# FP4 weights scaled and turned by diagonal matmuls, and head terms added by a tree

## The diff under test

Codes are now unpacked in nine units of up to four row tiles, in a layout whose four planes lie in runs of 16 words. GpSimd builds diagonal matrices of the scales. TensorE multiplies a block of codes by a diagonal matrix, which turns and scales it into PSUM; ScalarE copies the high part out, TensorE takes it off in the accumulator with a multiple of the identity, and ScalarE copies the low part. There are 17 chunks, two for each head of the first group, and the last two after it. The low part of the products is always VectorE's, GpSimd's products wait for an earlier convolution, and the maximum of the scales is found with two transposes. The eight terms of a head are added by three `tensor_tensor` additions. The order of channels within a block of 128 changes with it, as does the order of some steps on each engine.

```diff
             def sum_terms(n, s):
 
                 dve.wait_ge(conv_used, n + 1)
-                V.tensor_reduce(aT[:, :, s * HC:(s + 1) * HC], z[:, :, :].rearrange("p l (t c) -> p l c t", t=8),
-                                AX.X, ALU.add).then_inc(head_summed, 1)
+                H4, H2, H1 = 4 * HC, 2 * HC, HC
+                link(V.tensor_tensor(z[:, :, 0:H4], z[:, :, 0:H4], z[:, :, H4:2 * H4], ALU.add))
+                link(V.tensor_tensor(z[:, :, 0:H2], z[:, :, 0:H2], z[:, :, H2:2 * H2], ALU.add))
+                V.tensor_tensor(aT[:, :, s * HC:(s + 1) * HC], z[:, :, 0:H1], z[:, :, H1:2 * H1], ALU.add)\
+                    .then_inc(head_summed, 1)
...
+            def scale_diagonals(dst, src, order):
+
+                nc.gpsimd.affine_select(out=dst, in_=src, compare_op=ALU.is_equal, fill=0.0, base=0, pattern=order,
+                                        channel_multiplier=1).then_inc(diag_made, 1)
+
+            def gate_up_diagonals(c):
+
+                for k in range(4):
+                    for t in range(2):
+                        at = k * OT + 2 * c + t
+                        scale_diagonals(diag_gu[:, c, k, t, :].rearrange("p (j m) -> p j m", j=4),
+                                        over(sc[:, at:at + 1], [0, 4], [0, 32]), [[-1, 4], [-4, 32]])
+
+            def down_diagonals(p):
+
+                at = 4 * OT + 4 * p
+                for t in (0, 2):
+                    scale_diagonals(diag_d[:, p, t:t + 2, :], over(sc[:, at + t:at + t + 1], [1, 2], [0, P]),
+                                    [[0, 2], [-1, P]])
...
+            pool.wait_ge(scales_ready, 1)
+            for c in range(4):
+                gate_up_diagonals(c)
             pool.wait_ge(ctx_placed, 4)
             head(0, 0)
-            pool.wait_ge(scales_ready, 1)
-            scale_weights(0)
             head(1, 1)
...
+            for s in range(2, HG):
+                pool.wait_ge(conv_done, s - 1)
+                head(s, s)
+                if s + 4 < GU_CH:
+                    gate_up_diagonals(s + 4)
+                else:
+                    for p in range(3 * (s + 4 - GU_CH), 3 * (s + 5 - GU_CH)):
+                        down_diagonals(p)
...
-            def unpack(c):
+            def unpack(u):
...
+                n, src = unit_words(u)
+                code = codes[u % 2][:, 0:4 * n]
+                sign = signs[:, 0:4 * n]
+
+                def plane(v, j):
+                    v = v.rearrange("p (b j w) -> p b j w", j=4, w=16)[:, :, j, :]
+                    return v if u < GU_UNITS else v.rearrange("p (t q) w -> p t q w", t=NT)
...
                 for j in range(4):
                     shift = 9 - 4 * j
                     op = ALU.logical_shift_left if shift > 0 else ALU.logical_shift_right
-                    V.tensor_scalar(c32[:, j, :], src, abs(shift), 0x0E000E00, op, ALU.bitwise_and)
-                    last = V.tensor_scalar(sign[:, j, :], src, 12 - 4 * j, -0x7FFF8000,
+                    V.tensor_scalar(plane(code, j), src, abs(shift), 0x0E000E00, op, ALU.bitwise_and)
+                    last = V.tensor_scalar(plane(sign, j), src, 12 - 4 * j, -0x7FFF8000,
                                            ALU.logical_shift_left, ALU.bitwise_and)
                 link(last)
-                V.tensor_tensor(c32, c32, sign, ALU.bitwise_or).then_inc(codes_ready, 1)
+                V.tensor_tensor(code, code, sign, ALU.bitwise_or).then_inc(codes_ready, 1)
...
             for s in range(HG):
                 terms(s, s, 0)
-                if s == 1:
-                    split_low(2, 0)
-                unpack(BEFORE + s)
                 sum_terms(s, s)
-            dve.wait_ge(down_in, 16)
-            for c in range(BEFORE + HG, EARLY):
-                unpack(c)
+                if s + 1 == GU_UNITS:
+                    dve.wait_ge(down_in, 16)
+                unpack(s + 1)
+                if s + 2 < HG:
+                    split_low(s + 2, s % 2)
             post(0, first_slot)
-            unpack(EARLY)
...
+            def weights_high(c):
+
+                act.wait_ge(w_scaled, c + 1)
+                S.activation(placed_at(c, 0), pair_of_banks(c), ACT.Copy, scale=weight_factor(c)).then_inc(w_high, 1)
+
+            def weights_low(c):
+
+                act.wait_ge(w_rest, c + 1)
+                S.activation(placed_at(c, 1), pair_of_banks(c), ACT.Copy, scale=weight_factor(c)).then_inc(w_low, 1)
...
+            def scale_weights(c):
+
+                pe.wait_ge(codes_ready, unit_of(c) + 1)
+                pe.wait_ge(diag_made, 8 * (c + 1) if c < GU_CH else 8 * GU_CH + 2 * min(2 * (c - GU_CH) + 2, IT))
+                if c >= 2:
+                    pe.wait_ge(w_low, c - 1)
+                for i, at, code, by in blocks_of(c):
+                    last = T.matmul(psF[:, 2 * (c % 2) + i, at * P:(at + 1) * P], code, by, start=at == 0,
+                                    stop=False, skip_group_check=True)
+                last.then_inc(w_scaled, 1)
+
+            def take_high_off(c):
...
+                pe.wait_ge(w_high, c + 1)
+                minus = takeoff[:, 0 if c < GU_CH else 1, :]
+                high = placed_at(c, 0)
+                n = min(2, IT - 2 * (c - GU_CH)) if c >= GU_CH else 2
+                for i in range(n):
+                    rhs = high[:, 2 * i:2 * i + 2, :] if c < GU_CH else high[:, i, :]
+                    last = T.matmul(psF[:, 2 * (c % 2) + i, :], minus, rhs, start=False, stop=True,
+                                    skip_group_check=True)
+                last.then_inc(w_rest, 1)
+
+            def weights(c):
+
+                scale_weights(c)
+                if c:
+                    take_high_off(c - 1)
...
-            convolve(0, 0, 0)
-            turn_weights(0)
-            for s in range(1, HG):
+            for s in range(HG):
                 convolve(s, s, 0)
-                if s == 1:
-                    turn_weights(1)
-                turn_weights(BEFORE - 2 + s)
-            turn_weights(BEFORE - 2 + HG)
+                if s:
+                    weights(2 * s - 1)
+                weights(2 * s)
+            for c in range(NCH - 2, NCH):
+                weights(c)
+            take_high_off(NCH - 1)
             turn_back(0)
-            for c in range(BEFORE - 1 + HG, EARLY):
-                turn_weights(c)
             turn_split(0)
```

More of the change, by code:

```diff
@@ L17 @@
 F16 = mybir.dt.float16
+BF16 = mybir.dt.bfloat16
 I32 = mybir.dt.int32
@@ L31 @@
 CODE_BITS = 14
+W_SCALE = 2.0 ** (CODE_BITS + W_BITS)
 H_BITS = 10
@@ L168, in xattn_ffn @@
         scales_turned = sem("scales_turned")
-        scale_max = sem("scale_max")
-        scale_all = sem("scale_all")
         scales_ready = sem("scales_ready")
+        spread_made = sem("spread_made")
+        spread_turned = sem("spread_turned")
+        powers_ready = sem("powers_ready")
+        takeoff_made = sem("takeoff_made")
         constants_ready = sem("constants_ready")
+        diag_made = sem("diag_made")
         codes_ready = sem("codes_ready")
[L174 to L177, removed]
+        w_scaled = sem("w_scaled")
+        w_high = sem("w_high")
+        w_rest = sem("w_rest")
+        w_low = sem("w_low")
         bank_left = sem("bank_left")
@@ L209, in xattn_ffn @@
         pool_link = sem("pool_link")
[L212 to L244, removed]
+        NCH = 17
@@ new lines, in xattn_ffn, with unit_words, unit_of @@
+        GU_CH = 11
+        def unit_words(u):
+            if u < GU_UNITS:
+                n = min(4, OT - 4 * u)
+                return n * WG, packed_gu[:, 4 * u:4 * u + n, :].rearrange("p t (k w) -> p (t k) w", w=16)
+            n = min(4, IT - 4 * (u - GU_UNITS))
+            at = 16 * 4 * (u - GU_UNITS)
+            return NT * 16 * n, packed_d[:, :, at:at + 16 * n].rearrange("p t (q w) -> p t q w", w=16)
+        def unit_of(c):
+            return c // 2 if c < GU_CH else GU_UNITS + (c - GU_CH) // 2
@@ new lines, in blocks_of @@
+        def blocks_of(c):
+            u = unit_of(c)
+            code = codes[u % 2].bitcast(F16)
+            out = []
+            if c < GU_CH:
+                for k in range(4):
+                    for t in range(2):
+                        at = ((2 * (c % 2) + t) * 4 + k) * P
+                        out.append((k // 2, 2 * (k % 2) + t, code[:, at:at + P], diag_gu[:, c, k, t, :]))
+                return out
+            first = 2 * (c - GU_CH)
+            n = min(4, IT - 4 * (u - GU_UNITS))
+            for p in range(first, min(first + 2, IT)):
+                for t in range(4):
+                    at = (t * n + p - 4 * (u - GU_UNITS)) * P
+                    out.append((p - first, t, code[:, at:at + P], diag_d[:, p, t, :]))
+            return out
@@ new lines, in placed_at, with pair_of_banks @@
+        def placed_at(c, part):
+            if c < GU_CH:
+                return wgu[:, part, :, 2 * c * P:2 * (c + 1) * P]
+            first = 2 * (c - GU_CH)
```

(183 more changed lines are left out.)

112 lines of the change are left out of this document (34 added, 78 removed).

## The program it belongs to

```python
# attention part: k = v = ctx, q = layernorm(x), 32 heads of 8 channels
kv = einsum('bhil,bhjl->bijhl', k, v)
y = irfft(rfft(kv, n=2*L) * rfft(ssm_kernel, n=2*L), n=2*L)[..., :L]
out = y + kv * D
x = x + einsum('bijhl,bhil->bjhl', out, q)
# feed-forward part, I = 1408
w_gu = _FP4_LUT[nibbles(gate_up_packed)] * scales      # (2816, 512)
w_down = _FP4_LUT[nibbles(down_packed)] * scales       # (512, 1408)
gate, up = split(layernorm(x) @ w_gu.T)
y = (silu(gate) * up) @ w_down.T
x = x + y / sqrt(mean(y*y) + EPS)
```

## Where the time went without the edit

| what | value |
|---|---|
| median time of 3 runs | 641.25 us (640.9 to 641.61) |
| time of the profiled execution | 642.39 us |
| span of the profiled execution | 640.6 us |
| TensorE busy | 536.8 us (84%) |
| VectorE busy | 507.1 us (79%) |
| ScalarE busy | 239.0 us (37%) |
| GpSimd busy | 180.5 us (28%) |
| chain that ended last | TensorE 58%, VectorE 23%, issue 8%, ScalarE 4%, GpSimd 3%, DMA 3% |

### Its profile

How to read it: one execution, slowest core, us unless ns; L and a number is a source line. 1 busy time by engine, 2 the same in 40 slices (tenths; PEclk the granted TensorE clock), 3 DMA queues, 4 the chain that set the end, 5 groups by cost and what they waited for, 6 DMA issues and landing times.

```text
span 640.6 us, 8647 instructions
## 1 busy us (share of the span) xinstructions
PE 536.8 (84%) x3130; PEld 307.2 (48%) x3130; DVE 507.1 (79%) x917; ACT 239.0 (37%) x399; POOL 180.5 (28%) x117
## 2 busy tenths in 40 slices
PE   0645535632989999998899999998999999999995
PEld 0434324432555665554456655544556655444442
DVE  6999999999988988595799996958999969322222
ACT  2523554564683432125532312345232215222200
POOL 1573456334158774000233310003323100000000
PEclk9767787775899999999999999999999999999998
DMA  8200103000301010005211000051111001100001
GB/s 184 60 17 16 31 20 83 1 1 1 99 1 34 18 33 17 1 1 164 68 34 29 22 16 1 0 180 49 33 33 33 0 0 34 34 0 2 0 17 49
DMA packets 19498, 22.67 MB, mean 35 GB/s; under 512 B 4554, under 2 KB 13258, under 8 KB 19466
## 3 DMA queue, kind: packets, MB, share of 16 engines
q1 hardware_dynamic: 17162, 18.06, 10.6%
q10 hardware_dynamic: 2304, 4.20, 2.3%
HBM read 17.97 MB, written 4.28 MB: 35 GB/s over the span
## 4 chain that ended last, share of the span: by engine, by line
PE 58%; DVE 23%; issue 8%; ACT 4%; POOL 3%; DMA 3%; SPq 1%; ACTq 0%; DVEq 0%; POOLq 0%
PE psF L1010 27%; PE psF L1022 16%; PE psA L967 13%; DVE aT L526 4%; DVE xlT L606 4%; DVE hT L605 4%; DMA ct<-in_ctx_dram 3%; DVE hT L609 2%; DVE z L512 2%; POOL hT L360 1%; DVE small L451 1%; PE psA L986 1%; SPq L257 1%; PE psA L976 1%; ACT cn L752 1%
## 5 line engine op out<-in xcount | busy, mean ns | idle before, releaser
L1010 PE MATMUL psF<-xlT,wgu 128*128 128x512 f16 x1056 | 234.0, 380 | 0.0
L967 PE MATMUL psA<-kv,toe 128*128 128x288 f16 x960 | 143.7, 315 | 48.0 <-DVE z L519 33.4
L1010 PEld LDWEIGHTS psF<-xlT,wgu 128*128 128x128 f16 x1056 | 103.5, 98 | 119.6 <-issue 0.8
L967 PEld LDWEIGHTS psA<-kv,toe 128*128 128x128 f16 x960 | 101.4, 107 | 88.6 <-issue 48.9
L325 POOL TENSOR_TENSOR prod<-kT 128x1024 f32<-128x1024 f32 x32 | 76.8, 2399 | 224.3 <-ACT kT L734 129.8
L526 DVE TENSOR_REDUCE aT<-z 128x256 f32<-128x2048 f32 x32 | 118.7, 3708 | 0.3
L1022 PE MATMUL psF<-wd,hT 128*128 128x512 f16 x528 | 115.6, 379 | 0.0
L1022 PEld LDWEIGHTS psF<-wd,hT 128*128 128x128 f16 x528 | 51.5, 98 | 60.9
L734 ACT ACTIVATE hT<-sg 128x512 f16<-128x512 f32 x44 | 27.8, 631 | 94.8 <-DVE sg L616 94.8
L616 DVE SCALAR_TENSOR_TENSOR sg<-psF,cst,sg 128x512 f32<-128x512 f32 x44 | 32.7, 742 | 35.0 <-PE psF L1010 30.2
L734 ACT ACTIVATE kv<-prod 128x1152 f16<-128x1152 f32 x32 | 37.1, 1161 | 52.2 <-POOL prod L328 52.2
(11 more groups left out here) (114 smaller groups left out, 471.5 us busy)
## 6 DMA issues: line engine op xcount, KB each, us to landing
toe<-toe_scratch SPq DMA_DIRECT2D x32, 256.0 KB, 3.1
ct<-in_ctx_dram SPq DMA_DIRECT2D x16, 256.0 KB, 4.4
xt<-in_x_dram SPq DMA_DIRECT2D x16, 256.0 KB, 5.0
out_dram<-xt ACTq DMA_DIRECT2D x16, 256.0 KB, 2.9
xlT<-_ffn_gate_up_packed_dram SPq DMA_DIRECT2D x1, 704.0 KB, 9.1
packed_d<-n_L_ffn_down_packed_dram SPq DMA_DIRECT2D x1, 352.0 KB, 7.2
toe_scratch<-aT SPq DMA_DIRECT2D x1, 80.0 KB, 5.6
aT<-_L_xattn_ssm_kernel_dram SPq DMA_DIRECT2D x1, 64.0 KB, 1.8
```

What stands on the lines that cost most here:

```text
L967: last = T.matmul(psA[:, l, 0:NP_], toe[:, par, a, (l - m) * P:(l - m + 1) * P], kv[:, par, b, m * NP_:(m + 1) * NP_], start=(m == 0 and i ...
L1010: last = T.matmul(psF[:, 2 * par + which, :], wgu[:, a, k, c0:c0 + P], xlT[:, b, k, :], start=(k == 0 and i == 0), stop=(k == LB - 1 and i ...
```

## On the chip

The edit saved 4.8% of the run time.

The changed kernel takes 610.61 us (median of 4 runs, 610.32 to 610.86); the kernel before, timed beside it, takes 641.08 us: a ratio of 0.9522, 95% interval 0.951 to 0.9534. The span of the profiled execution falls from 640.6 to 609.1 us, by 31.5 us.

| stretch | before, us | after, us | difference |
|---|---|---|---|
| start to the terms of the first head | 40.8 | 36.4 | -4.4 |
| terms of the first head to those of the eighth | 88.8 | 70.3 | -18.4 |
| to the first group's rows turned, both parts | 31.7 | 30.9 | -0.9 |
| to the first convolution of the next group | 27.8 | 25.3 | -2.4 |
| eight heads beside the gate and up matmuls | 75.3 | 70.7 | -4.6 |

A forecast was written before the change was run, and what follows sets the result against it. VectorE was taken to bound the first group's heads, with TensorE close behind, and TensorE the later groups. Savings of 7 (heads) + 4 (preparation) + 8 (weights stretch) + 3 (next stretch), about 22 us, gave 620 us, range 606 to 633.

The forecast's parts named there:

- Unpacking was forecast at 3 to 4 us per head: VectorE in the first group's heads: 3 to 4 us of unpacking per head against about 6, with twice the words.
- The tree: Three additions replacing a head's reduction on VectorE: about 2.2 us instead of 3.70, 1.4 us saved per head.
- The forecast that later groups stay as they are: Groups after the first: bound by TensorE, so their time does not change.
- The term for the heads, 7 us: First group's eight heads: each falls to about 10.5 us, near 7 us saved for the eight.
- eight heads, about 11.4 us each: Kernel before, 41 to 132 us: VectorE busy 90.03 of 91 us, taken as eight heads of about 11.4 us.
- The forecast of the period after, 10.5 us: One first-group head after the change: VectorE needs 9.5 to 10 us, TensorE 10 to 11, so about 10.5 us.
- 1.3 more for the products: VectorE in each first-group head: gets back a subtraction of products, about 1.3 us more.
- The term for the stretch behind the heads, 8 us: Weights stretch, 132 to 165 us: only the last two chunks remain, so 33 us shrinks to about 25.
- The preparation: Ahead of the first head: a shorter preparation gives 4 us.
- The next stretches: Stretch after the weights, TensorE busy 74.72 of 75 us: loses only its few weight transposes, some 3 us.
- The way to 655 us: Diagonals cost GpSimd over 1 us each instead of 0.3, delay the first convolution by 25 us and pace the heads.

## Afterwards

### Why the prediction was right, and which terms were off

**The main cause.** The first group's heads are limited by VectorE, and its unpacking no longer stands still behind GpSimd's `tensor_tensor` operations: unpacking fell from 6.5 to 3.5 us per head, and these heads gave 18.4 of the 31.5 us. The prediction named this mechanism. In the kernel before, with GpSimd's subtraction of weights thinned to a sixteenth and VectorE untouched, the time fell by 16 us, to 625.8 us; in the changed kernel, one `tensor_tensor` of 2.26 us added to GpSimd in each of five heads cost 11.3 us in all, and 2.1 us in each of four of them by the trace. The change takes the scaling and subtraction of weights from GpSimd, gives it diagonals instead, and moves its products beside instructions of VectorE that read PSUM. Unpacking was forecast at 3 to 4 us per head, and the kernel came to 610.6 us where 620 us was forecast, in a range of 606 to 633.

**The tree.** The prediction priced it at 1.4 us per head from VectorE's pace alone (its own 3.70 less 2.2 us make 1.5). The three additions take 2.55 us against 3.66 us for the reduction, 1.1 us less, but with the reduction put back into the changed kernel the time rose by only 4.8 us, and the first group's heads by 1.8; the tree alone in the kernel before made it slower by 7.0 us, 648.7 us. So the tree is the smaller part of the gain. The step that was missing: an addition of two SBUF tensors waits for GpSimd's product (3.26 us instead of 1.21), and the reduction does not (3.75 us beside the same product). With the steps of the later heads in their old order, so that GpSimd's products ran beside the additions, the changed kernel took 623.9 us, 13.2 us more. The forecast that later groups stay as they are came true only because the change also moved GpSimd's products away from the additions, which the prediction never looked at.

**The term for the heads, 7 us, measured 18.4.** The step that failed is "eight heads, about 11.4 us each". It divided a stretch of 91 us by eight heads, but the stretch began with the first head's terms and ended 2 us into the eighth's; the true period, from terms to terms, is 88.8 / 7 = 12.7 us. The forecast of the period after, 10.5 us, was near the measured 10.0, but not by its own sum: 11.4 less 1.4 for the tree, less 2 to 3 for unpacking, and 1.3 more for the products make 8.3 to 9.3 us, where the prediction wrote 9.5 to 10. From the true period the measured parts do add up: 12.7 less 1.1, less 3.0, and 1.3 more make 9.9. The 10.5 itself came from TensorE, which did not come to limit these heads: VectorE is busy for 68.85 of 70.30 us and waits for TensorE only ahead of the eighth head's terms, for 0.53 us.

**The term for the stretch behind the heads, 8 us, measured 0.9.** The prediction saw that only two chunks of weights are left, and missed where they stand: ahead of the turning back of the rows in TensorE's program, so that rows summed at 111.7 us are turned at 119.4. With the turning put first the stretch takes 23.9 us instead of 30.9 and the kernel 605.5 us.

**The rest.** The preparation gave 4.4 us where 4 was forecast; no run isolates what in it did. The next stretches gave 7.0 us where 3 was forecast: 2.4 us to the first convolution and 4.6 us in the eight heads beside the gate and up matmuls, where the chain of the kernel before runs for a while through GpSimd's work on the last weights. That share was read from the two chains alone; no run isolates it. The way to 655 us did not come: the diagonals take 0.41 us, the double ones 0.65 us, and the first terms come earlier than before. That 620 us lay within 10 us of the result owes something to luck: the term for the heads was 11 us too small and that for the next stretches 4, against 7 us too much behind the heads.

### What to carry to other kernels

Before an operation is moved to or from GpSimd, read on the timeline what VectorE runs beside it: an unpacking or adding instruction can stand still for GpSimd's whole operation, though no semaphore joins them and the waits name nothing. Place GpSimd's `tensor_tensor` beside VectorE's reads of PSUM or its reductions, and price a replacement for a reduction by what runs beside it too. And take a period from one event to the same event of the next turn, never by dividing a window.

### What the runs showed of the hardware

The halt goes by the kind of VectorE's instruction, not by its size. Beside a GpSimd product of 2.2 us, an instruction of four elements per partition took 2.08 us (0.16 us in the same chain without it), `tensor_scalar` unpacking took 2.31 us, and an addition of two SBUF tensors 3.26 us. Not held up were `tensor_tensor` with one operand in PSUM (0.96 and 1.21 us as always) and `tensor_reduce` (3.75 beside 3.66 us). The side that came second waited: the operation added to GpSimd started 0.1 us ahead of the instruction that it held up. GpSimd seems to wait in its turn: where its product began inside a two-tensor subtraction of VectorE it took 2.62 us instead of 2.24, and its next small product took 1.44 us where it came behind an addition of two SBUF tensors, 0.46 us where it ran beside a reduction.

The Trainium skill, "SBUF — State Buffer", section "Who interferes with whom", states such a rule: VectorE and GpSimd share a pair of SBUF ports that whoever issues first holds for the whole instruction, VectorE needs it for two SBUF inputs or in a two-port mode, and a `tensor_reduce` "never contends" on this chip. The traces agree on the two that they show by kind: 3.26 us for the two-input addition beside a product, 3.75 us for the reduction; which mode the unpacking runs in, no trace here tells.

The diagonals (`affine_select`) hurt far less than a product. Beside the single ones the unpacking went on at 0.31 us from one instruction to the next, and at 0.20 us once they had ended; the second and third addition took their usual 0.69 and 0.42 us. The 1.45 us of the first addition, instead of 1.21, cannot be put down to them alone, because it also started 0.08 us behind GpSimd's small product of 0.45 us. Beside double diagonals alone it took 1.42 us in a later head, and the second 0.78. In the changed kernel a head held eight single ones, 4.01 us in all, which by these steps cost some 0.7 us of unpacking (an estimate), where one `tensor_tensor` of 2.26 us made a head 2.1 us longer.
